# Five engine programs written as straight lists in place of one shifted loop body each

## The diff under test

The five functions `body` and the loops over `s` go away, on every engine. In their place stands a list of calls, one for each operation of each batch. All operations of before are there, and none is new; their order on an engine differs. A second group of edits moves waits: some for the reuse of `pAtt` are taken only by the batches that need them in the new order, others are new, and `denominator` and `reciprocal` get a wait for their one buffer. The three waits in `warm_up`, `warm_late` and `turn_scores` are dropped or narrowed.

```diff
@@ TensorE, waits
             def warm_up(i):
-                if i == WARM:
-                    pe.wait_ge(lora_added, 1)
...
             def expert_hidden(n):
                 pe.wait_ge(col0_done, n + 1)
-                if n >= 1:
+                if not first(n):
+                    pe.wait_ge(x3z_done, n)
+                if n == 2:
+                    pe.wait_ge(th_done, n)
+                if n == 5:
                     pe.wait_ge(tv_done, n)
+                if n == 4:
+                    pe.wait_ge(smax_done, (n - 1) * TC + 1)
+                if n == 7:
+                    pe.wait_ge(smax_done, n * TC)
...
             def turn_scores(n):
                 pe.wait_ge(score_done, n + 1)
-                if n < B - 1:
+                if n == 1:
+                    pe.wait_ge(relu_done, n + 2)
+                if n == 4:
                     pe.wait_ge(gate2_act, n + 2)
...
             def warm_late(i):
-                if i == 0:
-                    pe.wait_ge(hid_done, B * PAIRS)
@@ TensorE, order (the head)
-            def body(s):
...
-            for s in range(13):
-                body(s)
             hidden_rows(0)
             centre_wout()
             warm_up(0)
+            lora_products(0)
             turn_blend()
             hidden_rows(1)
+            warm_up(1)
             small_rows(0)
+            warm_up(2)
+            context(0)
...
+            hidden_rows(2)
+            small_rows(1)
+            mods(0, 0)
...
+            gate(1)
+            warm_up(31)
+            mods(2, 2)
+            up(0, 0)
+            mods(2, 3)
+            up(0, 1)
+            out(1)
+            up(0, 2)
+            context(3)
+            up(0, 3)
+            small_rows(4)
+            up(0, 4)
+            up(0, 5)
+            mods(3, 0)
@@ TensorE, order (the end)
+            down(7, 5)
+            turn_scores(6)
+            down(7, 6)
+            down(7, 7)
+            turn_weights(5)
+            expert_hidden(7)
...
+            expert_gate(7)
+            pool_rows(5)
+            warm_late(5)
+            languages(7)
+            turn_weights(6)
+            warm_late(6)
+            turn_scores(7)
+            warm_late(7)
+            warm_late(8)
+            pool_rows(6)
+            turn_weights(7)
+            warm_late(9)
+            warm_late(10)
+            turn_last_weights()
+            pool_rows(7)
+            pool_last_rows()
@@ VectorE, waits
             def denominator(n):
...
+                if not first(n):
+                    dve.wait_ge(rden_done, n)
...
             def reciprocal(n):
                 dve.wait_ge(dcnt_done, n + 1)
+                if not first(n):
+                    dve.wait_ge(res_done, n * TC)
@@ VectorE, order (the end)
+            expert_weights(7)
+            add_shared(7)
+            reciprocal(5)
+            add_expert(7)
+            denominator(6)
+            result(5, 0)
+            result(5, 1)
+            add_language(7)
+            weigh_scores(7)
+            sum_scores(7)
+            mask_scores(7, 0)
+            mask_scores(7, 1)
+            reciprocal(6)
+            result(6, 0)
+            denominator(7)
+            result(6, 1)
+            reciprocal(7)
+            result(7, 0)
+            result(7, 1)
```

More of the change, by code:

```diff
@@ L318, in store @@
                 sp.dma_start(out_d[n:n + 1].rearrange("b (c p) e -> p (b c) e", p=P), at_batch(res, n)).then_inc(stored, 16)
-            def body(s):
[L322 to L334, removed]
-                body(s)
+            expert_in(0)
+            expert_out(0)
+            expert_in(1)
+            expert_out(1)
+            expert_in(2)
+            language(0)
+            mask_counts(0)
+            mask_rows(0)
+            expert_out(2)
+            expert_in(3)
+            language(1)
+            mask_counts(1)
+            mask_rows(1)
+            expert_out(3)
+            expert_in(4)
+            language(2)
+            mask_counts(2)
+            mask_rows(2)
+            store(0)
+            expert_out(4)
+            expert_in(5)
+            language(3)
+            mask_counts(3)
+            mask_rows(3)
+            store(1)
+            expert_out(5)
+            expert_in(6)
+            language(4)
+            mask_counts(4)
+            mask_rows(4)
+            store(2)
+            expert_out(6)
+            expert_in(7)
+            language(5)
+            mask_counts(5)
+            mask_rows(5)
+            store(3)
+            expert_out(7)
+            language(6)
+            mask_counts(6)
+            mask_rows(6)
+            store(4)
+            language(7)
+            mask_counts(7)
+            mask_rows(7)
+            store(5)
+            store(6)
+            store(7)
             sp.wait_ge(stored, 16 * B)
@@ new lines, in _ @@
+            count_table(3)
+            add_x(1)
+            gather(2, 3)
+            gather_last(2)
+            rest_x1(1)
+            add_beta(2)
+            count_table(4)
+            split_expert(1, 0)
+            split_expert(1, 1)
+            gather(3, 1)
+            add_eps(2)
+            root(2)
+            gather(3, 2)
+            add_beta(3)
+            add_x(2)
+            gather(3, 3)
+            gather_last(3)
+            rest_x1(2)
+            split_expert(2, 0)
+            add_beta(4)
@@ new lines, in _ @@
+            split_expert(2, 1)
+            gather(4, 1)
+            split_small(4)
+            add_eps(3)
+            root(3)
+            gather(4, 2)
+            add_x(3)
+            gather(4, 3)
+            gather_last(4)
+            rest_x1(3)
+            split_expert(3, 0)
+            split_expert(3, 1)
+            gather(5, 1)
+            add_eps(4)
+            root(4)
+            gather(5, 2)
+            add_x(4)
+            gather(5, 3)
+            gather_last(5)
+            rest_x1(4)
@@ new lines, in _ @@
+            split_expert(4, 0)
+            add_beta(5)
+            gather(6, 1)
+            split_expert(4, 1)
+            add_beta(6)
+            add_eps(5)
+            root(5)
+            gather(6, 2)
+            add_x(5)
+            gather(6, 3)
+            gather_last(6)
+            split_expert(5, 0)
+            rest_x1(5)
+            add_beta(7)
+            split_expert(5, 1)
+            add_eps(6)
+            gather(7, 1)
+            root(6)
+            add_x(6)
+            gather(7, 2)
@@ L670, in round_x1 @@
                 act.activation(x1hi[:, tokens(n)], x1T_ps, ACT.Copy).then_inc(x1_hi, 1)
[L672 to L763, removed]
@@ new lines, in _ @@
+            hidden_scores(0)
+            copy_x1(2)
+            round_x1(2)
+            gate(3)
+            chunk(2, 0)
+            round_expert(2, 1)
+            first_column(1)
+            square(3, 0)
+            relu(1)
+            square(3, 1)
+            chunk(2, 1)
+            expert_gate(1)
+            chunk(2, 2)
+            context_gate(5)
+            chunk(2, 3)
+            copy_x1(3)
+            round_x1(3)
+            round_expert(3, 0)
+            weights(0, 0)
+            gate(4)
@@ L778, in _ @@
+            weights(7, 0)
+            weights(7, 1)
+            copy_weights(7)
+            copy_last_weights()
         @block.tensor
@@ new lines, in _ @@
+            soma_rows(0)
+            lora_products(1)
+            mods(0, 1)
+            warm_up(6)
+            mods(0, 2)
+            warm_up(7)
+            lora_products(2)
+            hidden_rows(3)
+            mods(0, 3)
+            soma_rows(1)
+            warm_up(8)
+            context(1)
+            soma_rows(2)
+            warm_up(9)
+            warm_up(10)
+            small_rows(2)
+            mods(1, 0)
+            mods(1, 1)
+            warm_up(11)
+            warm_up(12)
@@ new lines, in _ @@
+            warm_up(13)
+            lora_products(3)
+            warm_up(14)
+            warm_up(15)
+            gate(0)
+            warm_up(16)
+            mods(1, 2)
+            soma_rows(3)
+            mods(1, 3)
+            warm_up(17)
+            warm_up(18)
+            out(0)
+            small_rows(3)
+            soma_rows(4)
+            warm_up(19)
+            warm_up(20)
+            warm_up(21)
+            context(2)
+            warm_up(22)
+            hidden_rows(4)
@@ new lines, in _ @@
+            down(0, 6)
+            down(0, 7)
+            up(1, 0)
+            up(1, 1)
+            expert_hidden(0)
+            mods(3, 3)
+            out(2)
+            context(4)
+            expert_gate(0)
+            up(1, 2)
+            up(1, 3)
+            up(1, 4)
+            up(1, 5)
+            mods(4, 0)
+            up(1, 6)
+            down(1, 0)
+            down(1, 1)
+            languages(0)
+            down(1, 2)
+            turn_x1(2)
+            mods(4, 1)
+            down(1, 3)
@@ new lines, in _ @@
+            up(1, 7)
+            down(1, 4)
+            gate(3)
+            down(1, 5)
```

(366 more changed lines are left out.)

581 lines of the change are left out of this document (281 added, 300 removed).

## What the kernel has to compute

```python
# layer 0: eight running averages over time, blended, gate a dense path, then a layernorm
ctx = causal_ema(x, tau_ctx)
gated = x * sigmoid(concat([x, ctx]) @ Wg.T + bg)
h1 = gelu(x @ Wn1.T + bn1)
mod = 0.5 + sigmoid(h1 @ Wn2.T + bn2)                 # 8 factors per token
temporal = sum over d of blend_w[d] * causal_ema(gated * mod[..., d], tau[d])
out = (gelu(x @ Wsoma.T + bsoma) * sigmoid(temporal @ Wtemp.T + btemp)) @ Wout
x = x + layernorm(out) * gamma + beta
# layer 1: a shared and a chosen expert, mixed by a gate on the first token
share = (gelu(x @ sWi0) * (x @ sWi1)) @ sWo
expert = (gelu(x @ wi0) * (x @ wi1)) @ wo
w = softmax(relu(concat([expert[:, 0], share[:, 0]]) @ g0) @ g1)
x = x + expert * w[:, 0] + share * w[:, 1]
# layer 2: low-rank product and embedding of the chosen language
x = x + x @ A.T @ Bm.T + emb
# layer 3: masked softmax of one score per token, pooled over the batch
p = softmax(where(mask, tanh(x @ W1 + b1) @ v, -1e30))
x = x + (p @ x) / cnt
```

## Baseline

| what | value |
| --- | --- |
| time, median of 3 runs | 160.42 us (159.88 to 160.7) |
| profiled execution, its own time | 160.78 us |
| its span in the trace | 159.0 us |
| TensorE (PE) busy | 151.6 us, 95% |
| VectorE (DVE) busy | 125.7 us, 79% |
| ScalarE (ACT) busy | 100.3 us, 63% |
| GpSimd (POOL) busy | 98.7 us, 62% |
| granted TensorE clock | full speed in all 40 slices |
| chain that ended last | PE 90%, DVE 4%, issue 3%, ACT 1% |

### Profiler output for the unedited kernel

The page is one execution under the profiler, slowest core; times in us unless marked ns, Lnnn a source line. Parts: engine busy times, 40 slices in busy tenths (PEclk is TensorE's granted clock), DMA queues, the critical chain, the costliest instruction groups (busy, mean ns, idle before and its releaser), DMA issues.

```text
span 159.0 us, 3360 instructions
## 1 busy us (share of the span) xinstructions
PE 151.6 (95%) x1026; PEld 136.8 (86%) x1026; DVE 125.7 (79%) x278; ACT 100.3 (63%) x243; POOL 98.7 (62%) x118
## 2 busy tenths in 40 slices
PE   7899999998999999999999999999999999999963
PEld 5668778795998999989999999989999999997852
DVE  0677999887999999999999999799974583473662
ACT  3689552669764552548784877578587867754550
POOL 6018985898999889776669876677677425300000
PEclk9999999999999999999999999999999999999999
DMA  4999300000120440251061116201711721311122
GB/s 118 266 360 315 131 4 4 0 0 6 14 117 0 145 160 0 70 175 66 6 196 43 66 37 186 102 20 48 228 68 41 224 77 33 110 70 33 42 99 68
DMA packets 10339, 14.91 MB, mean 94 GB/s; under 512 B 2114, under 2 KB 6082, under 8 KB 10322
## 3 DMA queue, kind: packets, MB, share of 16 engines
q1 hardware_dynamic: 10146, 14.50, 29.2%
q10 hardware_dynamic: 176, 0.20, 0.4%
HBM read 10.23 MB, written 1.05 MB: 71 GB/s over the span
## 4 chain that ended last, share of the span: by engine, by line
PE 90%; DVE 4%; issue 3%; ACT 1%; DVEq 0%; ACTq 0%
PE pAcc L849 17%; PE pL L831 9%; PE pL L832 9%; PE pL L833 9%; PE pPool L1019 5%; PE pL L784 4%; PE pHead L927 3%; PE pAcc L867 3%; PE pAtt L980 3%; PE pTail L946 2%; PE pL L1038 2%; PE pAtt L901 2%; PE pL L799 2%; PE pPool L1002 2%; PE pL L798 2%
## 5 line engine op out<-in xcount | busy, mean ns | idle before, releaser
L1400 DVE TENSOR_TENSOR_SCAN trace<-alpha_t,pHead 128x512 f32<-128x512 f32 x24 | 29.2, 1217 | 0.4
L1426 DVE TENSOR_TENSOR hid<-gact,pL 128x512 f32<-128x512 f32 x32 | 21.3, 670 | 7.0 <-ACT gact L597 6.1
L597 ACT ACTIVATE gact<-pL 128x512 f32<-128x512 f32 x32 | 19.1, 597 | 10.1 <-PE pL L833 9.8
L392 POOL TENSOR_TENSOR ewi_lo<-ew,ewi_hi 128x512 fp32r<-128x512 f32 x16 | 20.5, 1284 | 5.2 <-ACT ewi_hi L606 5.2
L404 POOL TENSOR_TENSOR mix<-mix,trace 128x512 f32<-128x512 f32 x16 | 20.4, 1278 | 0.6 <-DVE trace L1400 0.6
L831 PE MATMUL pL<-x1hi,swi_hi 128*128 128x256 f32 x64 | 20.7, 323 | 0.0
L831 PE MATMUL pL<-x1hi,ewi_hi 128*128 128x256 f32 x64 | 19.4, 304 | 0.0
L1389 DVE TENSOR_TENSOR pHead<-pHead,gated 128x512 f32<-128x512 f32 x24 | 16.6, 691 | 3.1 <-PE pHead L927 2.7
L832 PE MATMUL pL<-x1lo,ewi_hi 128*128 128x256 f32 x64 | 18.0, 282 | 0.0
L833 PE MATMUL pL<-x1hi,ewi_lo 128*128 128x256 f32 x64 | 18.0, 282 | 0.0
L832 PE MATMUL pL<-x1lo,swi_hi 128*128 128x256 f32 x64 | 18.0, 281 | 0.0
(11 more groups left out here) (167 smaller groups left out, 415.1 us busy)
## 6 DMA issues: line engine op xcount, KB each, us to landing
ew<-in_experts SPq DMA_DIRECT2D x8, 512.0 KB, 3.6
ewo<-in_experts SPq DMA_DIRECT2D x8, 256.0 KB, 2.6
mask<-masktab SPq DMA_DIRECT2D x8, 256.0 KB, 2.3
lang<-langtab SPq DMA_DIRECT2D x8, 160.0 KB, 3.0
out<-res SPq DMA_DIRECT2D x8, 128.0 KB, 1.8
xT<-in_xT SPq DMA_DIRECT2D x1, 512.0 KB, 6.8
swi<-in_swi SPq DMA_DIRECT2D x1, 512.0 KB, 7.7
xT<-in_xT SPq DMA_DIRECT2D x1, 384.0 KB, 6.0
```

Source lines behind the costliest of these rows:

```text
L392: pool.tensor_tensor(lo, w, hi.bitcast(F32), ALU.subtract).then_inc(ew_lo, 1)
L597: act.activation(gact[:, j % 2], bank(n, 2 * j)[:, :], ACT.Gelu_apprx_tanh).then_inc(gelu_done, 1)
L1400: dve.tensor_tensor_scan(trace[:, two].rearrange(flat), alpha_t[:, two].rearrange(flat), mod_ps(n, r).rearrange(flat), 0.0, ALU.mult, ALU. ...
L1426: dve.tensor_tensor(hid[:, 2 * j:2 * j + 2], gact[:, j % 2], bank(n, 2 * j + 1)[:, :], ALU.mult).then_inc(hid_done, 1)
```

## A guess before measuring

The prediction took TensorE to bound the kernel from the first `up` to the last `down`. Gains of 0.3 us (head), 1.1 us (waits) and 0.6 us (tail) sum to 2.0 us: 160.4 less 2.0 is 158.4 us, between 155.6 and 161.4 us.

## On the chip

The kernel now needs 1.2% less time.

| what | before | after |
| --- | --- | --- |
| time, median of 20 runs | 160.78 us (159.88 to 163.42) | 158.99 us (157.73 to 161.97) |
| ratio, 95% interval | | 0.9884, 0.9866 to 0.9903 |
| profiled execution, its own time | 160.78 us | 158.13 us |
| its span | 159.0 us | 156.3 us |

The changed kernel is 1.2% faster, 1.8 us by the medians. Its profiled execution was the second fastest of its twenty, while that of before was their median, so the two traces differ by more (2.7 us of span) than the kernels do.

The account below looks back on a forecast made before the run.

Parts of the forecast that it names:

- The middle is bound by TensorE: Between about 40 and 146 us TensorE is the bound, so a pass full of matmuls costs the same in any order.
- The head, 0.3 us: Before 40 us: VectorE sets the pace, operations before batch 0's first `up` stay much the same; 0.3 us gain.
- Half of two waits of 1.15 us on VectorE: TensorE's waits on VectorE at about 38.6 and 68.8 us: matmuls placed one by one fill half, 1.1 us gain.
- The tail, 0.6 us: From 146.33 us to the end: batch 5's results go ahead of batch 7's language addition on VectorE; 0.6 us gain.
- The way to a loss: Late operand holds an engine 0.5 us on each of six passes: 161.5 us; slower by over 0.5%: chance 0.17.

## Afterwards

### Why the prediction was right, and where its terms were off

The prediction was 158.4 us, from 2.0 us of gain on 160.4 us; measured were 158.99 us and 1.8 us (the kernel before took 160.78 us over the twenty runs). The main cause of the gain is that TensorE, the engine that bounds the kernel, starts the full middle earlier and idles less behind it, while the middle costs the same in either order. Up to 40 us TensorE idled 2.68 us before and 1.29 us now. Experiments put about 1.2 us of the time on the head and 0.9 us on the tail; together that is 0.3 us more than was measured, which is within their intervals. The mechanism of the forecast holds. That its sum came so near is in part luck: two of its three terms were too small and one was too large.

- "The middle is bound by TensorE, and no order changes that." This was right. From `out(1)` to the last `down` the traces have 106.48 us before and 106.38 us after. With the old order of the head put back under the new middle and tail, 0.2% of gain was left, where the new tail alone gave 0.6%.
- "The head, 0.3 us, since VectorE sets its pace and its operations are much the same." This is the term that was mis-sized. With the new head and the pass behind it alone, and one table preparation left in its old place, the kernel took 0.9924 of the time before, 1.2 us less; the old head put back into the changed kernel cost 1.5 us. From 20 to 30 us TensorE was busy for all of 10 us too, filler included, so a nearly full VectorE there did not say that nothing could be gained. The traces and runs show three changes. TensorE now works off `lora_products(0)` ahead of `context(0)`, where it would else wait for input. `turn_x1(0)`, `mods(2, 1)` and `gate(1)` no longer stand in TensorE's and ScalarE's queues behind `hidden_rows(4)`, work for batches 6 and 7 that the new list does 5 us earlier. And VectorE's own order matters: put back in the old order in the head, it took back about half of the head's shortening in the trace (0.9 of 1.9 us), and the changed kernel kept 0.8% of its 1.2%. How the rest divides is read from the traces only; `mods(2, 1)` alone, moved ahead of `hidden_rows(4)`, gained nothing (1.0025).
- "Half of two waits of 1.15 us on VectorE, at 38.6 and 68.8 us, 1.1 us." This was off: a piece of another engine in the chain is not idle time of TensorE. The waits of TensorE that stood there were 0.84 us and 0.3 us. The first belongs to the head and shrank to 0.24 us, though the VectorE operation behind it still took 1.20 us; about 0.7 us of that is time behind an operation of GpSimd, which the new order left as it was. The second is not in the new trace, and the middle is still no shorter by more than 0.1 us. Head and first wait together were forecast at 0.9 us and gave 1.2 to 1.5 us.
- "The tail, 0.6 us, because batch 5's results go ahead of batch 7's language addition." This was right, and somewhat larger: with the new tail alone the kernel took 0.9942 of the time before (0.9920 to 0.9963), 0.9 us. More moved than that one result: the pooling of batch 5 began at 146.2 us in place of 148.6, and the chain of the end no longer passes through the PSUM bank of batch 6. No run separates these moves.
- "The way to a loss: one late operand in strictly ordered queues." It did not happen to the whole, but it happened in partial orders. The new head under an otherwise old order took 0.9994 of the time before: TensorE waited 1.1 us for an operation of VectorE that stood behind `gated_x(3)`, which needs the `context(3)` that TensorE issued late. Cut a little later it took 0.9981, with 0.6 us of wait in `gate(2)`. Cut a whole pass later it took 0.9991, with 1.20 us of wait behind two table loads; with that one cause removed, 0.9924.

What stays open: the executions of the changed kernel spread over 157.73 to 161.97 us, where most of before's lie within 159.9 and 161.3. The spread is also there with the old head (159.33 to 162.66) and without the two extra table loads (158.47 to 163.78), and less with the new head over the old middle (160.03 to 161.02 and 159.55 to 160.35). That points at the new middle, but six runs with the new middle and VectorE's old head stayed within 158.55 and 159.87 us. So it is not shown what the spread goes with.

### What to carry to other kernels

In a stretch where one engine is full, only its idle time counts, and it is found ahead of the stretch (what must be done before the first full matmul) and behind it; look there for work of later batches in front of an operation that starts the next chain, on every engine that the chain passes. Orders of several engines are one object: in three kernels a good order up to a seam where they disagree gave back most or all of a gain of 1.2 us. Read a piece of another engine in the chain as a dependency, and take the price of a wait from the idle time of the engine that bounds. Where an operation in the chain is longer than others of its kind, look at what else ran at that moment before you try to move it.

### What the runs showed of the hardware

In one of these kernels the preparation of a table cost two loads, as an activation that needs the other table followed at once. Each load took 1.28 us, and the next activation began within 0.02 us of its end (56.21 + 1.28 = 57.49, start 57.51). The Trainium skill, "ScalarE: Activation LUTs", section "What ACT_TABLE_LOAD costs", has 1283 ns for the load, and by that the trace agrees. The section adds a drain of about 1380 ns to every switch, 2.66 us in all; here no such time lies ahead of the load (the activation before it ended at 54.68, the load began at 54.70) or behind it, and the measurement decides.

On VectorE an operation that reads what the one before it wrote starts later than one that does not. In the kernel before, `modulate` and its `scan` follow each other (start, length):

```profile
22.70 0.67 DVE L1389 TENSOR_TENSOR pHead<-pHead,gated 128x512 f32<-128x512 f32 x1
23.40 1.22 DVE L1400 TENSOR_TENSOR_SCAN trace<-alpha_t,pHead 128x512 f32<-128x512 f32 x1
```

and in the kernel after two of each go in pairs:

```profile
26.15 0.69 DVE L1707 TENSOR_TENSOR pHead<-pHead,gated 128x512 f32<-128x512 f32 x1
26.75 0.69 DVE L1707 TENSOR_TENSOR pPool<-pPool,gated 128x512 f32<-128x512 f32 x1
27.35 1.21 DVE L1718 TENSOR_TENSOR_SCAN trace<-alpha_t,pHead 128x512 f32<-128x512 f32 x1
```

The step after a `modulate` is 0.70 us where its own `scan` follows and 0.60 us where another operation does: 0.1 us for each scan that has something independent in front of it. Over the whole trace of the kernel before, the step is 0.70 to 0.74 us in 17 cases of the first kind and 0.58 to 0.61 us in 15 of the second.

VectorE's `y` (two input tiles, 128x256) takes 0.40 to 0.42 us, but when it began well inside an operation of GpSimd it ended 0.3 us after that one. In the kernel before this holds for the `y` at 38.64 us (1.14 us long; GpSimd until 39.49) and at 121.38 us (0.62 us; GpSimd until 121.73), and in the kernel after for the one at 36.92 us (1.20 us; until 37.84). With VectorE's old head in the changed kernel the `y` at 38.10 us found GpSimd idle and took 0.40 us. No run was made to test this.
